# Three loads reordered, chunk 0's blend split into two batches, and small moves between engines in turn 0 and in the last turn

## What was changed

SyncE issues the three mask loads right behind the round trip of the powers, ahead of chunk 1's transposed input, and the plain input of chunk 0 ahead of the weights of the projection and of gate and up. ACT issues the small table of columns ahead of its half of the q and k weights, and DVE takes over one conversion of chunk 0's transposed input. The blend of chunk 0 goes through its high part, low part, transposes, copy and projection one batch at a time. On ACT these halves stand behind the conversion of the projection's weights and ahead of the second gate and up conversion; on DVE the low part of the projection's weights and the first half stand ahead of the gating of the second batch. The inverse of chunk 0's softmax sum moves from POOL to DVE. In turn 0 the second batch of chunk 1's blend moves from POOL to DVE. In the turn before the last the pairing of group 1 is done in two halves, and its comparison stands ahead of the low part of x1T. In the last turn the two low parts move from POOL to DVE.

```diff
@@ SyncE
-            load_xT(1)
-            sp.dma_start(wo_raw, w_o).then_inc(wo_in, 16)
             sp.wait_ge(powers_out, 16)
             for k in range(NK):
                 sp.dma_start(wmask[:, k, P:SC],
...
+            load_xT(1)
+            load_x(0)
+            sp.dma_start(wo_raw, w_o).then_inc(wo_in, 16)
             load_gate_up(sp, 0)
-            load_x(0)
             load_gate_up(sp, 1)
@@ GpSimd
-                pool.wait_ge(gate_step, done + 4)
-                pool.tensor_tensor(zsum[:], zsum[:], minus1[:], ALU.pow).then_inc(gate_step, 1)
+                if inverse:
+                    pool.wait_ge(gate_step, done + 4)
+                    pool.tensor_tensor(zsum[:], zsum[:], minus1[:], ALU.pow).then_inc(gate_step, 1)
...
-            gate_softmax(0)
+            gate_softmax(0, False)
...
-            blend(1)
+            blend(1, (0,))
...
-            for k in range(2):
-                hs_low(CHUNKS - 2, 1, k)
             stats2(CHUNKS - 2)
@@ ScalarE
+            act.dma_start(cols[:], columns).then_inc(small_in, 16)
             act.dma_start(wqk_raw[:, 0:4 * D], w_qk[:, 0:4 * D]).then_inc(wqk_in[0], 16)
-            act.dma_start(cols[:], columns).then_inc(small_in, 16)
...
+            def half_high(b):
+                act.wait_ge(bl_first, b + 1)
+                high(blhl[:, 2 * b:2 * b + 2, 0], bl[:, 2 * b:2 * b + 2], half_hi)
+
+            def half_copy(b):
+                act.wait_ge(half_turned, b + 1)
+                high(blT[:, b * T:(b + 1) * T], ps_a[1 - b][:, 0:T], half_ready)
...
             for k in range(KT):
                 act.wait_ge(wqk_in[k], 16)
                 high(wqk_h[:, k], wqk_raw[:, k * 4 * D:(k + 1) * 4 * D], whi_qk)
-                xT_high(0, (k,))
+            act.wait_ge(xT_hi, 1)
+            xT_high(0, (1,))
...
             high(wo_h[:], wo_s, whi_wo)
+            half_high(0)
+            half_high(1)
+            half_copy(0)
+            half_copy(1)
             gate_up_high(0, 1)
-            bl_high(0)
-            blT_copy(0)
             gate_up_high(1, 0)
@@ VectorE
-                pair_up(c, 1, 0)
-                if turn_more:
-                    qk_low(n + 1, 0)
-                pair_up(c, 1, 1)
-                if turn_more:
-                    qk_low(n + 1, 1)
-                x1T_low(n)
-                pair_up(c, 1, 2)
-                beaten(c, 1)
+                    pair_up(c, 1, 0)
+                    qk_low(n + 1, 0)
+                    pair_up(c, 1, 1)
+                    qk_low(n + 1, 1)
+                else:
+                    for i in range(2):
+                        for step in range(3):
+                            one_pair(c, 1, i, step)
+                    beaten(c, 1, 3)
+                x1T_low(n)
+                if turn_more:
+                    pair_up(c, 1, 2)
+                    beaten(c, 1)
...
                 select(p, 1, 1)
+                hs_low(p, 1, 0)
                 times_up(c, 0, 2)
-                one_pair(c, 0, 0)
...
+                hs_low(p, 1, 1)
...
-                dve.wait_ge(hs_lo, c * 4)
                 times_up(c, 1, 0)
...
                 gate(1, 1, ps_a[0])
+                first_blend(1, 1)
                 pair_up(0, 0, 0)
+                bl_low(1)
                 pair_up(0, 0, 1)
-                bl_low(1)
...
-            xT_low(1)
+            dve.wait_ge(gate_step, 4)
+            dve.reciprocal(zsum[:], zsum[:]).then_inc(gate_step, 1)
+            xT_low(1, (0,))
             gate(0, 0)
             first_blend(0)
-            gate(0, 1, ps_a[0])
-            first_blend(1)
             dve.wait_ge(whi_wo, 1)
             dve.wait_ge(scaled_wo, 1)
             low(wo_l[:], wo_s, wo_h[:], wlo)
-            bl_low(0)
+            half_low(0)
+            gate(0, 1, ps_a[0])
+            first_blend(1)
+            half_low(1)
+            xT_low(1, (1,))
             low_gate_up(0, 1, 0)
             low_gate_up(0, 1, 1)
@@ TensorE
-            add_x(ps_u)
-            turn_blend(0)
+            add_x(ps_u, (0, 1))
+            turn_half(0)
+            add_x(ps_u, (2, 3))
+            pe.wait_ge(wlo, 2)
+            project_half(0)
+            turn_half(1)
             pe.wait_ge(xT_lo, 2 * KT)
             qk_part(1, ps_g[0], 0, 0)
-            pe.wait_ge(wlo, 2)
-            project(0, ps_u, False)
+            project_half(1)
             qk_part(1, ps_g[0], 0, 1)
```

More of the change, by code:

```diff
@@ L150, in seq_postln_kernel @@
         bl_first, bl_late = sem("bl_first"), sem("bl_late")
+        half_hi, half_lo, half_turned, half_ready = (sem(n) for n in ("half_hi", "half_lo", "half_turned", "half_ready"))
         end_moments, end_mean, end_step = sem("end_moments"), sem("end_mean"), sem("end_step")
@@ L291, in _, with gate_softmax @@
                                expo.unsqueeze(1).to_broadcast([P, NK, NG]), ALU.pow).then_inc(dpow_ready, 1)
-            def gate_softmax(n):
+            def gate_softmax(n, inverse=True):
                 z = v_sb[:, :, NK * D:NK * D + NK]
@@ L311, in gate_softmax, with blend @@
                                    ALU.mult).then_inc(gates_ready, 1)
-            def blend(n):
-                for b in range(CB):
+            def blend(n, batches=range(CB)):
+                for b in batches:
                     t = slice(2 * b, 2 * b + 2)
@@ L317, in blend @@
                     pool.tensor_tensor(bl[:, t], gated[:, t, 0, :], gated[:, t, 1, :], ALU.add).then_inc(bl_step, 1)
-                    pool.wait_ge(bl_step, n * CB - CB + b + 1)
+                    pool.wait_ge(bl_step, n * CB - CB + b if n > 1 else 1)
                     pool.tensor_tensor(bl[:, t], bl[:, t], gated[:, t, 2, :], ALU.add).then_inc(blended, 1)
@@ L381, in norm2 @@
                                        ALU.add).then_inc(y_end_ready if part else y_ready, 1)
[L383 to L387, removed]
             def turn(c):
@@ L464, in v_copy @@
                     high(v_sb[:, 2 * k:2 * k + 2], banks[k][:, 0:2 * VG].rearrange("p (t v) -> p t v", t=2), v_ready)
+            def half_high(b):
[4 more added lines that the diff above has]
+                high(blT[:, b * T:(b + 1) * T], ps_a[1 - b][:, 0:T], half_ready)
             def bl_high(n):
-                if n == 0:
-                    act.wait_ge(bl_first, CB)
+                if n == 1:
+                    act.wait_ge(bl_first, CB + 1)
+                    act.wait_ge(blended, 1)
                 else:
-                    act.wait_ge(blended, n * CB)
+                    act.wait_ge(blended, n * CB - 1)
                 high(blhl[:, :, 0], bl[:], bl_hi)
             def blT_copy(n):
-                act.wait_ge(blT_done, n + 1)
+                act.wait_ge(blT_done, n)
                 high(blT[:], ps_a[0][:], blT_ready)
@@ L755, in first_norm, with first_blend, half_low @@
                                       rstd1[:, t:t + 1], ALU.add, ALU.mult).then_inc(x1_ready, 1)
-            def first_blend(b):
+            def first_blend(b, n=0):
                 t = slice(2 * b, 2 * b + 2)
-                dve.wait_ge(gated_done, b + 1)
+                dve.wait_ge(gated_done, n * CB + b + 1)
                 dve.tensor_tensor(bl[:, t], gated[:, t, 0, :], gated[:, t, 1, :], ALU.add).then_inc(bl_late, 1)
-                dve.wait_ge(bl_late, b + 1)
+                dve.wait_ge(bl_late, n + b + 1)
                 dve.tensor_tensor(bl[:, t], bl[:, t], gated[:, t, 2, :], ALU.add).then_inc(bl_first, 1)
+            def half_low(b):
+                t = slice(2 * b, 2 * b + 2)
+                dve.wait_ge(half_hi, b + 1)
+                low(blhl[:, t, 1], bl[:, t], blhl[:, t, 0], half_lo)
             def bl_low(n):
-                dve.wait_ge(bl_hi, n + 1)
+                dve.wait_ge(bl_hi, n)
                 low(blhl[:, :, 1], bl[:], blhl[:, :, 0], bl_lo)
@@ L803, in pair_up, with one_pair @@
                     dve.tensor_tensor(lo_p, a, b, ALU.min).then_inc(pairs_done, 1)
-            def one_pair(c, i, step):
+            def one_pair(c, g, i, step):
                 a, b = habs[:, i], habs[:, 2 + i]
                 if step == 0:
-                    dve.wait_ge(abs_ready, c * 8 + (3 + i))
+                    dve.wait_ge(abs_ready, c * 8 + (g * GRP + 3 + i))
                     dve.tensor_tensor(hi_p[:, i], a, b, ALU.max).then_inc(pairs_done, 1)
@@ L896, in end_group @@
                 hi, wins, two, lean = hi_p[:, :, cols], first_wins[:, :, cols], both[:, :, cols], tilt[:, :, cols]
-                after = c * 6 + (6 + 3 * part)
+                after = c * 6 + (9 + 3 * part)
                 dve.tensor_tensor(hi, a, b, ALU.max).then_inc(pairs_done, 1)
@@ L938, in last_turn @@
                 select(p, 1, 1)
+                hs_low(p, 1, 0)
                 times_up(c, 0, 2)
-                one_pair(c, 0, 0)
-                one_pair(c, 0, 1)
+                hs_low(p, 1, 1)
+                one_pair(c, 0, 0, 0)
+                one_pair(c, 0, 0, 1)
                 times_up(c, 0, 3)
```

(40 more changed lines are left out.)

## The program it belongs to

```
q = x @ Wq;  gate = softmax(x @ Wg)
for i in range(3):
    k, v = x @ Wk[i], x @ Wv[i]
    w = sigmoid(decay_logits[i]) ** max(t - s - 1, 0) * (t > s)
    blended += gate[..., i:i+1] * ((q @ k.T * w) @ v)
x = layernorm(x + blended @ Wo * out_scale)
h = silu(x @ w_gate) * (x @ w_up)
h = h, of each four neighbours the two of largest magnitude kept, the others 0
x = layernorm(x + h @ w_down)
```

## Where the time went without the edit

| what | us |
|---|---|
| median of 3 runs | 411.44 |
| the profiled execution's own time | 411.23 |
| its span in the trace | 409.4 |
| PE busy | 398.0 (97%) |
| PE weight loads busy | 351.5 (86%) |
| DVE busy | 324.5 (79%) |
| ACT busy | 195.3 (48%) |
| POOL busy | 152.3 (37%) |
| PE busy in 0 to 30 us | 25.69 |
| PE busy in 80 to 380 us | 299.33 |
| PE busy in 400 us to the end | 3.70 |

### One profiled run, no edit

One profiled execution on the slowest core, in us unless ns is written; L12 is line 12 of the kernel. 1 busy time (PEld: TensorE's weight loads), 2 busy tenths in 40 slices (PEclk: granted clock), 3 DMA queues, 4 the chain that ended last, 5 costly groups with the idle time before them and its releaser, 6 DMA issues.

```text
span 409.4 us, 6620 instructions
## 1 busy us (share of the span) xinstructions
PE 398.0 (97%) x2499; PEld 351.5 (86%) x2499; DVE 324.5 (79%) x559; ACT 195.3 (48%) x404; POOL 152.3 (37%) x202
## 2 busy tenths in 40 slices
PE   7989999999999999999999999999999999999994
PEld 4878878899888988989888898989988898887893
DVE  3864799968979588877979679795887869688996
ACT  5655347432845146360673408542383515634542
POOL 2438324042641426331470326405164234615015
PEclk9999999999999999999999999999999999999998
DMA  5983031700046000730009000360005100010003
GB/s 150 294 268 80 0 105 26 206 2 2 1 103 180 2 0 2 179 105 1 2 6 249 29 2 0 68 166 2 0 2 129 52 2 1 2 51 0 2 0 104
DMA packets 19378, 26.33 MB, mean 64 GB/s; under 512 B 1801, under 2 KB 14994, under 8 KB 19346
## 3 DMA queue, kind: packets, MB, share of 16 engines
q1 hardware_dynamic: 19058, 25.77, 22.4%
q10 hardware_dynamic: 288, 0.13, 0.2%
HBM read 12.52 MB, written 4.20 MB: 41 GB/s over the span
## 4 chain that ended last, share of the span: by engine, by line
PE 83%; DVE 9%; ACT 2%; issue 2%; POOL 2%; DMA 1%; POOLq 0%; ACTq 0%; DVEq 0%
PE ps_g L1073 7%; PE ps_u L1073 7%; PE ps_u L1075 6%; PE ps_u L1074 6%; PE ps_g L1074 6%; PE ps_g L1075 6%; PE ps_y L1223 6%; PE ps_y L1225 6%; PE ps_y L1224 6%; PE ps_a L1138 4%; PE ps_a L1074 3%; PE ps_a L1075 3%; PE ps_a L1073 3%; PE ps_a L1156 2%; PE ps_a L1155 2%
## 5 line engine op out<-in xcount | busy, mean ns | idle before, releaser
L485 ACT ACTIVATE sil_all<-ps_g 128x512 f32<-128x512 f32 x64 | 37.7, 591 | 107.6 <-PE ps_g L1075 107.6
L791 DVE TENSOR_TENSOR h_all<-sil_all,ps_u 128x512 f32<-128x512 f32 x64 | 43.7, 683 | 30.0 <-PE ps_u L1075 25.4
L1223 PE MATMUL ps_y<-wd_h,hs_h 128*128 128x256 f32 x224 | 64.5, 288 | 0.0
L1225 PE MATMUL ps_y<-wd_h,hs_l 128*128 128x256 f32 x224 | 62.5, 279 | 0.0
L1224 PE MATMUL ps_y<-wd_l,hs_h 128*128 128x256 f32 x224 | 62.5, 279 | 0.0
L491 ACT ACTIVATE habs<-h_all 128x512 f32<-128x512 f32 x64 | 40.1, 626 | 34.8 <-DVE h_all L791 30.6
L1073 PE MATMUL ps_g<-x1T_h,wgu_h 128*128 128x512 f32 x128 | 52.0, 406 | 0.7 <-DVE h_all L791 0.5
L1073 PE MATMUL ps_u<-x1T_h,wgu_h 128*128 128x512 f32 x128 | 51.5, 402 | 0.0
L1074 PE MATMUL ps_g<-x1T_l,wgu_h 128*128 128x512 f32 x128 | 50.6, 395 | 0.0
L1075 PE MATMUL ps_g<-x1T_h,wgu_l 128*128 128x512 f32 x128 | 50.5, 395 | 0.0
L1075 PE MATMUL ps_u<-x1T_h,wgu_l 128*128 128x512 f32 x128 | 50.5, 395 | 0.0
(11 more groups left out here) (242 smaller groups left out, 1013.8 us busy)
## 6 DMA issues: line engine op xcount, KB each, us to landing
xT_in<-in_x_t SPq DMA_DIRECT2D x16, 256.0 KB, 4.5
xin<-in_x SPq DMA_DIRECT2D x8, 512.0 KB, 5.2
qdup<-qk SPq DMA_DIRECT2D x14, 256.0 KB, 3.5
kst<-k SPq DMA_DIRECT2D x28, 128.0 KB, 2.8
out_y<-x SPq DMA_DIRECT2D x7, 512.0 KB, 3.7
h_all<-in_w_gu SPq DMA_DIRECT2D x4, 512.0 KB, 8.2
kst<-qk SPq DMA_DIRECT2D x14, 128.0 KB, 3.8
x<-in_w_down SPq DMA_DIRECT2D x1, 512.0 KB, 9.9
```

The lines of the kernel that those rows point to most:

```text
L485: act.activation(sil[m % 2], ps_g[m % 2][:], ACT.Silu).then_inc(sil_ready, 1)
L791: dve.tensor_tensor(h[g][:, m], sil[m % 2], ps_u[m % 2][:], ALU.mult).then_inc(h_ready, 1)
L1223: pe.matmul(dst, hs_h[g][:, m, cols], wd_h[:, g, j], start=opens, stop=False, skip_group_check=True)
L1225: mm = pe.matmul(dst, hs_l[g][:, m, cols], wd_h[:, g, j], start=False, stop=closes, skip_group_check=True)
```

## Timing with the edit

About level: a run takes 0.50% more time than it did.

The changed kernel takes 413.34 us (median of six runs, 413.13 to 414.83) beside 411.50 us of the kernel before on the same chips (six runs, 410.62 to 412.36). The ratio is 1.0050, with a 95% interval of 1.0037 to 1.0063: slower by about 1.8 us. The profiled execution has a span of 411.0 us, 1.6 more than before.

A forecast was written before the change was run, and what follows sets the result against it. PE was taken as the bound, busy 299.3 of 300 us between 80 and 380 us. Start-up +1.3, turn 0 -0.6 and end -1.4 sum to -0.7 us: 410.7 us, 8 times in 10 between 409.2 and 412.2.

The forecast's parts named there:

- Start-up, the delay: Start-up: weights land 0.5 us later, then a serial chain; POOL's statistics start at 27.6 us, not 26.33; loss 1.3 us.
- Start-up, what the delay sets off: Start-up, behind the later norm: the prediction named no cost beyond the 1.3 us loss itself.
- Turn 0: Turn 0: PE's 0.68 us wait for chunk 1's blend shrinks, additions taking 0.3 us on DVE, not 1.4 on POOL; gain 0.6.
- Last turn: End: DVE's stretched 2.88 us comparison and PE's waits go, pairs fill idle time, against 2.4 us added to DVE; gain 1.4.
- Turn before the last: Between 80 and 380 us: PE's work unchanged, no loss counted; pairs fill DVE's 2.44 us idle ahead of x1T_low.
- The rival that was named: Start-up: weights land 3 us later behind the bulk, loss 3.8 us instead of 1.3, 413.2 us; slower by over 0.3%: 0.16.

## Review

### Why the prediction was wrong

The forecast was 410.7 us, 0.7 less than before, from 409.2 to 412.2; measured were 413.34 us, 1.8 more than before. The main cause is the blend of chunk 0 in two halves, placed ahead of the second weight conversion on ACT and around the low part of the projection's weights on DVE: with it put back to one piece and all else of the change kept, the kernel took 409.63 us, 1.8 us less than the kernel before and 3.7 us less than the changed one.

- **Start-up, the delay (forecast +1.3 us, measured +1.4).** The forecast walked along the serial chain behind the landing of the first gate and up weights: second half, its copy, second conversion, low parts on DVE and on POOL, statistics. It put POOL's statistics at 27.6 us and the trace has 27.77. That the number fits is in part luck: two of its sizes were off and cancelled. The weights were put 0.5 us later, behind chunk 0's input, and landed 0.6 us earlier; and from landing to the start of POOL's low parts it took 7.3 us instead of 6.0. More than half of that is in the transposes and copy of the second half, 1.5 us (21.88 to 23.34) instead of 0.7, since PE's list has the first half's projection (at 21.98) ahead of those transposes (22.53).
- **Start-up, what the delay sets off (forecast nothing, measured +1.4 us).** This is the step that failed. The forecast priced the later norm at the time by which it was later. But the work that PE had to fill the wait was done 0.8 us sooner, and PE stood idle for 2.97 us where it had waited 0.75; after that the granted clock was at the lower level, 1.2 GHz, from about 31.8 to 35.2 us, and the lag grew from 1.44 us at the transposes to 2.86 us in the first turn. With eleven idle matmuls put into the gap the clock stayed full in the trace, the start-up was 1.3 us shorter and the kernel took 412.21 us, 1.1 less. In the kernel with POOL's statistics moved ahead of its low parts, six executions at a mean clock of 0.998 had spans of 408.9 to 409.5 us, three at 0.994 had 410.9 to 411.0, and one at 0.990 had 412.5. The Trainium skill, TensorE: Matmul & The Clock Gate, section "What's actually happening", has the same two levels and calls the slow stretch at a kernel's start "run-variable"; these executions of one kernel, with their different mean clocks, agree, though the stretch here lies behind a gap.
- **Turn 0 (forecast -0.6, measured -0.6).** PE's wait of 0.68 us for the transposes of chunk 1's blend is gone, with the additions on DVE at 0.29 us each instead of 1.3 to 1.4 on POOL.
- **Last turn (forecast -1.4, measured -1.3).** The two low parts moved from POOL to DVE end the stretch of a comparison on DVE to 2.88 us; it takes 0.68. With the third step of the pairing and its comparison put back behind the low part of the transposed norm (x1T_l) the last turn kept 1.14 of its 1.28 us, so the early pairs are not its source; the move off POOL is what is left, though it was not undone alone.
- **Turn before the last (forecast nothing, measured +0.65).** This is a second step that failed. The forecast said that nothing is changed between 80 and 380 us, where PE was busy for 299.3 of the 300 us; but the pairing stands there, at 356 to 361 us, and PE came to wait 0.42 us for POOL. And it counted DVE's idle time ahead of x1T_l as free for the pairing steps. DVE was free but POOL was not: it was computing the norm that x1T_l waits for, and with the pairing steps beside it its power took 1.34 us instead of 1.03 and two tiles 2.26 us instead of 1.84. With part of the pairing put back they took 1.03 and 1.09 us and the 0.65 us were gone. The Trainium skill, SBUF — State Buffer, section "Who interferes with whom", says that a DVE instruction with two SBUF inputs contends with a GpSimd instruction that reads SBUF; the durations of the tiles and of the comparison in the last turn agree. That of the power agrees less clearly, as it took 1.03 us in the kernel before too, where a pairing step on DVE began 0.1 us after it.
- **The rival that was named** (weights 3 us late behind the bulk, 413.2 us) gives nearly the measured time and is not what happened: the weights came earlier, and with the reordered loads kept and the blend in one piece the start-up was 0.6 us shorter than before.

In the traces the forecast's -0.7 us becomes +1.6 us by 1.4 for the clock and 0.65 for the turn before the last; the other three terms are off by less than 0.2 us each.

What stays open is how the delay divides within the split. Counted from the landing of the first gate and up weights, POOL's low parts start after 7.3 us in the changed kernel and after 4.5 with the blend in one piece. With the second conversion back ahead of the halves on ACT, alone, it was 6.7 us; with the second batch back ahead of the projection's low part on DVE, alone, 6.5. The rest was seen to go only with both orders and the halves undone together; both orders undone with the halves kept was not tried. What the reordered loads are worth alone was not tried either, nor were the two low parts put back on POOL alone.

### What to carry to other kernels

Splitting a step into halves adds turns to every engine's list: here every half came back to ACT, DVE and PE in strict lists, and a weight conversion that others waited for stood behind the last of them. Price a later start on PE by what PE still has to do meanwhile, and not by the delay alone: the gap of 3 us with half clock behind it cost another 1.1 us of the median. Idle time of DVE was not free here while POOL had work of the path beside it.

### What the runs showed of the hardware

With a gap of 2.97 us on PE the granted clock went to the lower level 1.3 us after PE had resumed, with one of 2.95 us 0.4 us before it resumed. Behind a gap of 2.15 us, with POOL's statistics moved ahead of its low parts, it stayed full in the profiled execution, but three other executions of that kernel have a lower mean clock and 1.8 us more of span. And the place of the fall changes its price: with the second weight conversion back ahead of the halves on ACT the clock was at 0.50 from about 23 to 26.6 us, ahead of the norm, and full behind it, and the kernel took 1.6 us less although its norm came as late as in the changed kernel. It was not free there: executions of that kernel at a mean clock of 0.995 or less have spans some 0.8 us longer than those at 0.998 or more.
